# Causal mask by ScalarE copies instead of identity matmuls, with a new order of the attention turn

**Trace summary.** How to read it: one execution, slowest core, us unless ns; L and a number is a source line. 1 busy time by engine, 2 the same in 40 slices (tenths; PEclk the granted TensorE clock), 3 DMA queues, 4 the chain that set the end, 5 groups by cost and what they waited for, 6 DMA issues and landing times. The chain is left out here.

```text
span 793.9 us, 16421 instructions
## 1 busy us (share of the span) xinstructions
PE 715.5 (90%) x5774; PEld 412.0 (52%) x5774; DVE 560.6 (71%) x932; ACT 456.9 (58%) x740; POOL 373.6 (47%) x389
## 2 busy tenths in 40 slices
PE   5788999999999999999997646998999989999997
PEld 4454565555555555555564322224555545555575
DVE  4878988888888888888888555765765666655631
ACT  5555775666656666566677425765445554555540
POOL 0333354434444344443442312997655665656641
PEclk9998999999999999999999768999999999999999
DMA  9600000000000000000000000000000000000111
GB/s 295 215 12 11 2 8 1 1 1 0 1 0 1 1 0 1 0 1 1 1 2 2 2 0 1 1 1 1 1 0 1 1 0 28 27 0 1 47 73 41
DMA packets 17337, 15.54 MB, mean 20 GB/s; under 512 B 10751, under 2 KB 11018, under 8 KB 17294
## 3 DMA queue, kind: packets, MB, share of 16 engines
q1 hardware_dynamic: 15710, 11.84, 4.8%
q10 hardware_dynamic: 1584, 3.15, 1.1%
HBM read 10.59 MB, written 4.19 MB: 19 GB/s over the span
## 5 line engine op out<-in xcount | busy, mean ns | idle before, releaser
L1290 DVE SCALAR_TENSOR_TENSOR gate<-bank,s_gu,gate 128x512 f32<-128x512 f32 x132 | 98.9, 749 | 88.4 <-PE bank L1252 76.6
L1251 PE MATMUL bank<-w_high,v_gu 128*128 128x512 f16 x352 | 136.0, 386 | 10.8 <-DVE w_low L690 4.4
L1252 PE MATMUL bank<-w_low,v_gu 128*128 128x512 f16 x352 | 134.1, 381 | 0.0
L741 DVE TENSOR_REDUCE xneg_max<-bank 128x8 f32<-128x1024 f32 x64 | 77.9, 1218 | 20.4 <-PE bank L429 20.2
L876 ACT ACTIVATE xprob<-bank 128x1024 f32<-128x1024 f32 x64 | 65.6, 1025 | 31.7 <-PE bank L436 31.5
L1330 ACT ACTIVATE up_last<-bank,s_gu 128x512 f32<-128x512 f32 x44 | 30.3, 689 | 91.7 <-PE bank L1252 91.7
L1410 POOL TENSOR_TENSOR up_last<-up,up_last 128x512 f32<-128x512 f32 x44 | 56.9, 1294 | 54.4 <-ACT up_last L1330 54.4
L1251 PEld LDWEIGHTS bank<-w_high,v_gu 128*128 128x128 f16 x352 | 34.1, 97 | 92.5 <-DVE gate L1290 25.3
L1216 PE MATMUL bank<-wd_high,h_high 128*128 128x512 f32 x132 | 75.9, 575 | 2.6 <-DVE gate L1290 2.6
L989 POOL TENSOR_TENSOR by_sin<-qk,cst 128x256 f32<-128x256 f32 x64 | 51.7, 828 | 55.2 <-DVE qk L709 55.2
L384 PE MATMUL bank<-w_high,z_high 128*128 128x512 f16 x192 | 74.2, 387 | 3.3 <-DVE w_low L371 2.4
(11 more groups left out here) (152 smaller groups left out, 1608.2 us busy)
## 6 DMA issues: line engine op xcount, KB each, us to landing
out<-ctx_all SPq DMA_DIRECT2D x16, 256.0 KB, 2.0
x_all<-in_x SPq DMA_DIRECT2D x1, 3584.0 KB, 14.2
raw_w<-in_L_attn_Wqkv_w ACTq DMA_DIRECT2D x3, 1024.0 KB, 10.2
bias<-in_L_attn_Wqkv_b SPq DMA_DIRECT2D x1, 768.0 KB, 10.0
words<-in_L_ffn_gate_up_packed SPq DMA_DIRECT2D x11, 64.0 KB, 3.0
x_all<-in_x SPq DMA_DIRECT2D x1, 512.0 KB, 9.0
xq_stack<-xmax_rows SPq DMA_DIRECT2D x32, 4.0 KB, 1.7
words<-in_L_ffn_down_packed SPq DMA_DIRECT2D x11, 32.0 KB, 3.4
```

The costliest lines, as they stand in the source:

```text
L741: nc.vector.tensor_reduce(xneg_max[:].rearrange("p (u h) -> p u h", u=2)[:, :, XG * j:XG * (j + 1)], x01[:].rearrange("p (u g k) -> p u g ...
L1251: nc.tensor.matmul(unit_bank(n, m)[:], values, z_high[:, n % 2, g, :], start=True, stop=False)
L1252: nc.tensor.matmul(unit_bank(n, m)[:], values, z_low[:, n % 2, g, :], start=False, stop=True).then_inc(t_pe.sem, 1)
L1290: nc.vector.scalar_tensor_tensor(acc[:, slot, :], unit_bank(n, m)[:], s_gu[:, w * IT:(w + 1) * IT, :][:, it, g:g + 1], acc[:, slot, :], AL ...
```

**Starting point.**

| what | us |
|---|---|
| median of 3 runs | 794.63 (794.54 to 794.95) |
| the profiled execution's own time | 796.07 |
| span of the profile | 793.9 |
| TensorE matmuls busy | 715.5 (90%) |
| VectorE busy | 560.6 (71%) |
| ScalarE busy | 456.9 (58%) |
| GpSimd busy | 373.6 (47%) |

**Task.**

```python
x = x + _L0_attn_ref(_layernorm(x, axis=-1), L0_attn_Wqkv_w, L0_attn_Wqkv_b)
x = x + _L0_xattn_ref(_layernorm(x, axis=-1), ctx_512, ctx_512)
x = x + _L0_ffn_ref(_layernorm(x, axis=-1), L0_ffn_gate_up_packed, ...)
...
    # inside the self-attention
    scores = jnp.einsum('bthd,bshd->bhts', q, k * scale)
    causal_mask = jnp.triu(jnp.full((S, S), NEG_INF, dtype=scores.dtype), 1)
    scores = scores + causal_mask
    attn = jax.nn.softmax(scores, axis=-1)
```

**Patch.** For six of the eight uses per turn (uses 2 and 3 of `self_scores`, all four of `self_scores_t`) ScalarE copies the mask into the bank, and the score matmuls add to it. The first two uses of a turn keep the mask matmul. The order of the turn is changed on TensorE, VectorE, ScalarE and GpSimd. Cut to its core:

```diff
             def self_scores(j):
                 s = score[j % 2][:].rearrange("p (h k) -> p h k", h=4)
-                nc.tensor.matmul(s, ident16, bc(mask_qk, 1, 4), start=True, stop=False, skip_group_check=True)
+                if j < 2:
+                    nc.tensor.matmul(s, ident16, bc(mask_qk, 1, 4), start=True, stop=False, skip_group_check=True)
...
             def self_scores_t(j):
                 s = score[j % 2][:].rearrange("p (h q) -> p h q", h=4)
-                nc.tensor.matmul(s, ident16, bc(mask_kq, 1, 4), start=True, stop=False, skip_group_check=True)
...
+            def seed(j, mask):
+
+                nc.scalar.copy(score[j % 2][:].rearrange("p (h k) -> p h k", h=4), bc(mask, 1, 4)).then_inc(a2_act.sem, 1)
...
+            if exists(a):
+                act.wait_ge(*a2_dve.after(a, "m0"))
+                seed(2, mask_qk)
             if exists(d):
                 cross_exp(3)
...
+            if exists(a):
+                act.wait_ge(*a2_dve.after(a, "m1"))
+                seed(3, mask_qk)
...
+            if exists(a):
+                act.wait_ge(*a2_dve.after(a, "m2"))
+                seed(0, mask_kq)
...
                 nc.scalar.copy(max_rows[:], t0[0:NH, 0:P]).then_inc(a2_act.sem, 1)
+                act.wait_ge(*a2_dve.after(a, "m3"))
+                seed(1, mask_kq)
...
                 self_exp(0)
                 self_exp(1)
+                act.wait_ge(*a2_act.after(a, "e0"))
+                seed(2, mask_kq)
+                act.wait_ge(*a2_act.after(a, "e1"))
+                seed(3, mask_kq)
                 self_exp(2)
                 self_exp(3)
```

On TensorE the transposed scores move ahead of the V projection (and each use waits for its copy):

```diff
             project(1, q1, (3,), "k")
             if has_tile(t, 0):
                 gate_up_transposes(0)
-            if has_tile(t, 1):
-                down_transposes(1)
+            if exists(a):
+                pe.wait_ge(*shift_row.after(a, "self"))
+                pe.wait_ge(*a2_act.after(a, "seed_t0"))
+                self_scores_t(0)
+            if exists(c):
+                pe.wait_ge(*a3_dve.after(c, "qs0"))
+                pe.wait_ge(*a3_act.after(c, "ks"))
+                pe.wait_ge(*a4_dve.after(c - 1, "att"))
+                cross_scores(0)
+            if exists(a):
+                pe.wait_ge(*a2_act.after(a, "seed_t1"))
+                self_scores_t(1)
             if exists(t):
                 pe.wait_ge(*a1_dve.after(t, "bq"))
                 if first(t):
                     pe.wait_ge(*w_dve.after(0, "w11"))
             project(2, q0, (0,))
...
             project(2, q0, (1,))
```

On VectorE the unpacking of a batch of weights moves to the head of the turn, ahead of the low part of the projections' input:

```diff
             zs = extra_z(t)
+            if batch(t) is not None:
+                dve.wait_ge(*i_words(batch(t)))
+                dve.wait_ge(*u1_pe.after(batch(t) - 1, "gu"))
+                dve.wait_ge(*u1_act.after(batch(t) - 1, "rows"))
+                codes(dve, batch(t), magnitude, sign, u_dve)
             if first(t):
...
             if exists(t):
                 dve.wait_ge(*a1_act.after(t, "zt"))
                 nc.vector.tensor_tensor(z1_low[:].rearrange("p k q -> p (k q)"), t0[:], z1_high[:].rearrange("p k q -> p (k q)"),
                                         ALU.subtract).then_inc(a1_dve.sem, 1)
```

More of the change, by code:

```diff
@@ L287, in decoder_layer @@
         a1_pool = Steps(sem("a1_pool"), "sin_q lq sin_k lk")
-        a2_pe = Steps(sem("a2_pe"), "qs0 qs1 ks0 ks1 s0 s1 s2 s3 max st0 st1 st2 st3 pv den ob db")
-        a2_act = Steps(sem("a2_act"), "ks0 ks1 max e0 e1 e2 e3 o den")
+        a2_pe = Steps(sem("a2_pe"), "qs0 ks0 qs1 ks1 s0 s1 s2 s3 max st0 st1 st2 st3 pv den db ob")
+        a2_act = Steps(sem("a2_act"), "ks0 ks1 seed2 seed3 seed_t0 max seed_t1 e0 e1 seed_t2 seed_t3 e2 e3 o den")
         a2_dve = Steps(sem("a2_dve"), "qs0 qs1 m0 m1 m2 m3 inv att")
@@ L294, in decoder_layer @@
         a3_dve = Steps(sem("a3_dve"), "stats mean_var var z qs0 m0 m1 m2 m3")
-        a3_pool = Steps(sem("a3_pool"), "lk rstd lq")
+        a3_pool = Steps(sem("a3_pool"), "rstd lk lq")
         a4_pe = Steps(sem("a4_pe"), "max st0 st1 st2 st3 pv ob")
@@ L469, in pe_turn @@
                 nc.tensor.transpose(t1[0:2 * NH, 0:P], xneg_max[:], ident).then_inc(a4_pe.sem, 1)
+            if exists(a):
+                pe.wait_ge(*a1_pool.after(a, "lq"))
+                pe.wait_ge(*a2_act.after(a - 1, "e2"))
+                pe.nop(nofuse=True)
+                stacks(q16, 0, s0_16)
             if exists(t):
@@ L478, in pe_turn @@
                 last.then_inc(a1_pe.sem, 1)
+            if first(t):
+                pe_weights(pe, 1)
             if exists(a):
[L480 to L486, removed]
                 pe.wait_ge(*a1_pool.after(a, "lk"))
@@ L490, in pe_turn @@
                 stacks(k16, 0, s1_16)
[L491 to L497, removed]
+                pe.wait_ge(*(a4_act.after(d, "max") if exists(d) else unpacked(t - 1, "gu")))
+                pe.nop(nofuse=True)
+                stacks(q16, 1, t1_16)
             if exists(d):
@@ L505, in pe_turn @@
                 stacks(k16, 1, t0_16)
[L506 to L509, removed]
+            if exists(t):
+                pe.wait_ge(*a1_dve.after(t, "low"))
+                if first(t):
+                    pe.wait_ge(*w_dve.after(0, "w3"))
+            project(0, q0, (0,))
             if exists(d):
@@ L513, in pe_turn @@
             project(0, q0, (1,))
[L514 to L517, removed]
+            if exists(a):
+                pe.wait_ge(*a2_dve.after(a, "qs0"))
+                pe.wait_ge(*a2_act.after(a, "ks0"))
+                self_scores(0)
             project(0, q0, (2,))
[L519 to L523, removed]
             if exists(d):
@@ L526, in pe_turn @@
                 cross_scores_t(2)
+            if exists(a):
+                self_scores(1)
             project(0, q0, (3,), "q")
-            if exists(a):
-                pe.wait_ge(*a2_dve.after(a, "m1"))
-                self_scores(3)
             if exists(t):
@@ L537, in pe_turn @@
                 cross_scores_t(3)
+            if zs[0] is not None:
+                pe.wait_ge(*a1_dve.after(NB - 1, "bv"))
+                pe.wait_ge(*l_dve.after(zs[0] - 1, "low"))
+                pe_transposed(pe, zs[0], z1, q0)
             if exists(c):
@@ L542, in pe_turn @@
                 cross_queries(0, t1_16)
+            if first(t):
+                pe_weights(pe, 2)
+            if exists(a):
+                pe.wait_ge(*a2_dve.after(a, "qs1"))
+                pe.wait_ge(*a2_act.after(a, "ks1"))
+                pe.wait_ge(*a2_act.after(a, "seed2"))
+                self_scores(2)
+            if exists(c):
                 pe.wait_ge(*(a2_act.after(a, "ks1") if exists(a) else a2_dve.after(c, "inv")))
@@ L548, in pe_turn @@
                 cross_sums()
+            if exists(a):
+                pe.wait_ge(*a2_act.after(a, "seed3"))
+                self_scores(3)
             project(1, q1, (1,))
+            if exists(c):
+                pe.wait_ge(*a3_pool.after(c, "lk"))
+                pe.wait_ge(*a3_dve.after(c, "qs0"))
+                cross_keys(t1_16)
             if exists(a):
@@ L559, in pe_turn @@
                 last.then_inc(a4_pe.sem, 1)
[L560 to L565, removed]
+            project(1, q1, (2,))
             if zs[1] is not None:
@@ L568, in pe_turn @@
                 pe_transposed(pe, zs[1], z1, q0)
+            if has_tile(t, 0):
+                down_transposes(0)
             project(1, q1, (3,), "k")
@@ L571, in pe_turn @@
                 gate_up_transposes(0)
-            if has_tile(t, 1):
-                down_transposes(1)
[L574 to L578, removed]
             if exists(a):
                 pe.wait_ge(*shift_row.after(a, "self"))
-                pe.wait_ge(*a2_dve.after(a, "m2"))
+                pe.wait_ge(*a2_act.after(a, "seed_t0"))
                 self_scores_t(0)
@@ L588, in pe_turn @@
             if exists(a):
-                pe.wait_ge(*a2_dve.after(a, "m3"))
+                pe.wait_ge(*a2_act.after(a, "seed_t1"))
                 self_scores_t(1)
+            if exists(t):
+                pe.wait_ge(*a1_dve.after(t, "bq"))
+                if first(t):
+                    pe.wait_ge(*w_dve.after(0, "w11"))
+            project(2, q0, (0,))
             project(2, q0, (1,))
-            if exists(a):
-                pe.wait_ge(*a2_act.after(a, "e0"))
-                self_scores_t(2)
             if exists(c):
@@ L598, in pe_turn @@
             if exists(a):
-                pe.wait_ge(*a2_act.after(a, "e1"))
+                pe.wait_ge(*a2_act.after(a, "seed_t2"))
+                self_scores_t(2)
+            if has_tile(t, 1):
+                down_transposes(1)
+            if exists(a):
+                pe.wait_ge(*a2_act.after(a, "seed_t3"))
                 self_scores_t(3)
-            if has_tile(t, 1):
-                gate_up_transposes(1)
             project(2, q0, (2,))
@@ L628, in pe_turn @@
                 pe_transposed(pe, zs[2], z1, q0)
+            project(2, q0, (3,), "v")
```

(135 more changed lines are left out.)

2 lines of the change are left out of this document (removed).

**After the run.** The kernel now needs 2.4% more time.

The changed kernel takes 814.06 us (812.59 to 815.78, 4 runs) against 794.71 us before: 1.0239 of the time, with a 95% interval of 1.0219 to 1.026. It is slower by 19.4 us, where 782 us had been forecast. The profiled execution has a span of 810.5 us, 16.6 us over the 793.9 us of before.

A forecast was written before the change was run, and what follows sets the result against it. The prediction took TensorE to bound the kernel where the change acts. From 794.6 us it took 21 for mask matmuls and added 5 for waiting and 3 for unpacking: 782 us, with 768 to 796 holding it 8 times in 10.

The forecast's parts named there:

- TensorE bounds the steady turns: Steady turns: TensorE busy 185.63 of 190 us, so work taken from it should show in the span unless it becomes waits.
- Six a turn are 1.3 us; over 16 tiles that makes 21 us: TensorE's queue, each turn: six mask matmuls removed at 0.22 us each, a gain of 21 us over 16 tiles.
- The longer chain through the copies: Each bank goes from VectorE's maximum or the exponential through a ScalarE copy to TensorE, about 0.6 us longer; new order can hide it.
- I expect some 0.3 us of waiting a turn, about 5 us in all: First transposed score matmul, now before the first V projection: less work after the maximum's DMA, so TensorE waits, 5 us added.
- I allow 3 us: Early turns: weight unpacking at the head of VectorE's turn delays the low part that the projections need, 3 us added.
- The way to a slower end that was named: Longer copy chain and unpacking leave TensorE waiting some 2 us each turn, ending near 804 us; slower in all had 0.17.

**Why the prediction was wrong.**

The main cause of the 19.4 us is one block that the change moved along with everything else: the unpacking of the packed weights, which went to the head of VectorE's turn in the six turns that have it. Moved alone into the kernel before, it made that kernel 31.7 us slower (795.68 to 827.42 us). Put back in the changed kernel, with ScalarE's scaling of its rows, it took the ratio to the kernel before from 1.0239 to 1.0034. It holds about 5 us of VectorE's time, and at the head it stands in front of the low part of the tile (what ScalarE's 16-bit copy of the normalized input leaves over), which TensorE needs before it can go on: TensorE stood still for 13.0 us in turns 1 to 3 and 5.6 us in turn 15, and 11.6 us in the first turn (1.8 us with the block put back), where the block also waits 7.4 us for its transfer.

Point by point:

- TensorE bounds the steady turns: right. Mask matmuls taken away there shortened each turn, 24.80 to about 24.16 us, 6.9 us over 11 turns.
- "Six a turn are 1.3 us; over 16 tiles that makes 21 us": the mechanism was right, the size was not. The 0.22 us between two starts was read rightly; in the kernel before, matmuls of the same shape start at 171.48, 171.70 and 171.91 us. The Trainium skill, page "TensorE: Matmul & The Clock Gate", section "Back-to-back issue gap", has N/2.4 + 2.5 ns, so 216 ns, for a single matmul of N = 512 columns, and this trace agrees with its 0.22 us; that section's 131 ns for a sustained stream is not seen here, where runs of such matmuls follow each other at 0.22 us. With all mask matmuls back in the new order, a steady turn took 0.9 us more, and the whole kernel 13.3 us more. The 0.4 us a turn that are missing match in size a wait for a maximum on VectorE that this order has only with the copies.
- The longer chain through the copies can be hidden by the order: right. Copies of 590 ns each fitted on ScalarE, and no steady wait for them shows on TensorE's matmuls.
- "I expect some 0.3 us of waiting a turn, about 5 us in all", at the first transposed scores, as the price of the order: near in size for a steady turn by luck, and wrong in place. That use was not held in the steady turns. The wait that came is 0.7 us a turn, for the DMA of the cross-attention maxima, and with a wait for a cross maximum gone the order alone lengthened a steady turn by 0.26 us (25.06 against 24.80 us with all mask matmuls in both). Over the whole kernel the order seems to cost more than this term holds, as the sum below suggests.
- "I allow 3 us" for the unpacking at the head, in the early turns: this is the step that failed. The block's size is 16 us as the change has it (814.06 to 798.22 us when it is put back). It was priced as a delay that idle time of TensorE in the early turns would mostly take up. Some of it was taken up there: in turns 1 to 3 the wait for row maxima fell from 6.5 to 0.5 us while the 13.0 us for the low part came in. With the block put back only 1.3 of the 13.4 us between the two profiled spans came back in these turns, since TensorE then waited 11.9 us for two steps that stand behind the block on VectorE. The rest came back at the start (3.9 us), in turns 15 and 16 (5.6 us) and behind them (2.6 us). The sum left these stages out: the block stands in six turns, the first and the late ones among them, and TensorE's list is in order, so a stop in front of the stacks (the transposed queries and keys of the scores) stops all that stands behind them.
- The way to a slower end that was named, copies and unpacking leaving TensorE waiting 2 us in each turn, had the second half of the cause, but the copies are a gain and the steady turns got shorter. Its sum was off by 2 us, too: 794.6 - 21 + 32 makes 806 us and not 804.

Of the 32 us between the forecast of 782 us and the 814.06 us, some 13 are the block (16 for 3 us), some 8 the mask matmuls (13.3 for 21 us), and some 11 are left. They would be the rest of the new order, at 16 us where 5 us had been allowed. This last figure is an estimate: the whole new order with all mask matmuls cost 31.7 us (795.68 to 827.38 us), and the block's 16 us are taken from that, although they were measured with the copies in place. No run has the rest of the order by itself.

Two other explanations fall. The copies of the mask are a gain in every group of turns from the second tile on: with mask matmuls in their place, in the same order, turns 1 to 3 took 90.64 us instead of 86.08, and turns 15 and 16 took 64.99 instead of 63.49. The granted clock is not what separates the changed kernel from the one with the unpacking put back: they ran 72.8 and 71.9 us at the lower of its two levels (1.2 GHz), and the second span is 13.4 us shorter. Both are some 25 us more than the 47.2 us of the kernel before; what this costs them was not measured apart.

What stays open: with the unpacking put back the kernel is still 0.3% slower than before, although its steady turns keep their 7 us. The start is 4.6 us longer, turns 1 to 3 are 3.9 us and turns 15 and 16 are 2.7 us longer. In the start, 3.3 us came back when the projection weights were prepared in the old order as well, but the whole kernel was not faster then (799.02 against 798.22 us, on another chip). In the other turns TensorE waits for VectorE's steps behind the unpacking; which part of the new order causes that was not taken apart.

**What to carry to other kernels.**

A change that wins on the steady turn can lose more in the turns that are not steady: sum the stages with extra work by themselves, and ask for each block that moves what stands behind it on its engine and who waits for that. Long work with a late consumer belongs behind short work that another engine waits for, however early its own input is there. Where a diff mixes a new operation with a new order, run each part alone before either is judged: here the operation won 13 us and one moved block lost 16.

**What the runs showed of the hardware.**

An instruction of the unpacking took about four times as long where it met GpSimd's work: in turn 2 of the changed kernel VectorE's L220, which takes the sign bits, took 1.43 us instead of 0.35, from 67.94 to 69.37, and GpSimd's residual addition ran from 67.79 to 69.14. In each of turns 1, 2, 3, 15 and 16 one instruction or more of the block took over 1.3 us; it adds about 1 us a turn (some 2 us in turn 15), but the kernel before had such meetings too (one of its instructions, L222, took 1.56 us instead of 0.56, from 64.27 us on), so it is no main part of the loss. The Trainium skill, page "SBUF — State Buffer", section "SBUF: two separate sides", says that VectorE in some modes and GpSimd take a shared pair of ports as an exclusive lock for a whole instruction, so that the other one is blocked and not slowed; the trace agrees in so far as this instruction ended 0.2 us after GpSimd's.
